# Layer 0's experts: the order of TensorE's work over the tiles, and rows in buffers of their own

**Trace summary.** How to read it: one execution, slowest core, us unless ns; L and a number is a source line. 1 busy time by engine, 2 the same in 40 slices (tenths; PEclk the granted TensorE clock), 3 DMA queues, 4 the chain that set the end, 5 groups by cost and what they waited for, 6 DMA issues and landing times. The chain is left out here.

```text
span 3480.4 us, 35055 instructions
## 1 busy us (share of the span) xinstructions
PE 2807.1 (81%) x9605; PEld 1288.5 (37%) x9606; DVE 1461.6 (42%) x2642; ACT 753.4 (22%) x1148; POOL 1206.6 (35%) x865
## 2 busy tenths in 40 slices
PE   5876855799998345437989898796699999999998
PEld 2332321544443122113333333542344444445454
DVE  5999998501110111115565663621223233223232
ACT  3534542200000000002333332200111111111111
POOL 5555555111110011012554632077233333333333
PEclk8989989799999667767999999798799999999999
DMA  5222222110000754552437400155766655665644
GB/s 208 74 64 66 68 60 77 76 44 3 12 12 35 279 184 168 186 164 70 135 87 193 113 1 2 36 193 197 222 141 137 142 109 123 168 152 136 141 92 71
DMA packets 269641, 386.36 MB, mean 111 GB/s; under 512 B 48370, under 2 KB 163891, under 8 KB 269554
## 3 DMA queue, kind: packets, MB, share of 16 engines
q1 hardware_dynamic: 211234, 243.23, 21.8%
q0 software_dynamic: 58320, 142.02, 17.8%
HBM read 237.38 MB, written 160.53 MB: 114 GB/s over the span
## 5 line engine op out<-in xcount | busy, mean ns | idle before, releaser
L1724 PE MATMUL e_psg<-e_wgu,e_xsT 128*128 x1280 | 591.9, 605 | 30.5 <-SPq L1570 16.1
L1603 POOL DMA_INDIRECT out_x<-e_yo,e_dest x160 | 254.3, 1589 | 646.1 <-DMA out_x<-e_yo,e_dest 490.6
L547 PE MATMUL ps_y<-hc,ident 128*128 128x512 f32 x512 | 266.5, 654 | 159.3 <-POOL hc L269 158.7
L269 POOL TENSOR_TENSOR hc<-hs,bcst 128x1024 f32<-128x1024 f32 x128 | 300.3, 2346 | 234.0 <-DVE ps_b L444 234.0
L734 POOL DMA_INDIRECT slots_in<-r_xn,scat x192 | 187.7, 978 | 436.9 <-DVE r_xn L840 377.6
L1724 PEld LDWEIGHTS e_psg<-e_wgu,e_xsT 128*128 128x128 f32 x1280 | 232.2, 191 | 274.1 <-issue 272.6
L1740 PE MATMUL e_pso<-e_wd,e_hT 128*128 x640 | 300.8, 592 | 0.7 <-DVE e_hT L1668 0.7
L450 DVE TENSOR_TENSOR_SCAN hs<-dA,ps_b 128x1024 f32<-128x1024 f32 x128 | 292.6, 2286 | 15.3 <-ACT dA L367 11.0
L1673 DVE TENSOR_TENSOR e_h<-e_psg,e_sg 128x256 f32<-128x256 f32 x160 | 67.9, 424 | 546.3 <-ACT e_sg L1633 546.3
L975 PE MATMUL r_ps_g<-r_xnT,r_wg 128*128 (+1 forms) x480 | 220.7, 603 | 0.0
L994 PE MATMUL r_ps_t<-r_wd,r_h 128*128 128x512 f32 x480 | 209.6, 597 | 11.3 <-DVE r_h L806 11.3
(11 more groups left out here) (343 smaller groups left out, 3665.1 us busy)
## 6 DMA issues: line engine op xcount, KB each, us to landing
e_xs<-slots_in POOLq DMA_DIRECT2D x160, 272.0 KB, 5.0
slots_in<-zeros SPq DMA_DIRECT2D x160, 256.0 KB, 2.3
bcst<-bc_rows SPq DMA_DIRECT2D x128, 256.0 KB, 4.1
e_wd<-in_wd SPq DMA_DIRECT2D x64, 512.0 KB, 9.4
e_wg<-in_wg SPq DMA_DIRECT2D x16, 1408.0 KB, 6.3
e_wu<-in_wu SPq DMA_DIRECT2D x16, 1408.0 KB, 10.6
e_wgu<-in_wg SPq DMA_DIRECT2D x32, 512.0 KB, 5.9
e_wgu<-in_wu SPq DMA_DIRECT2D x32, 512.0 KB, 7.2
```

The source lines that it names most:

```text
L269: pool.tensor_tensor(hc[:, it % 2, half(h), :], hs[:, it % 2, half(h), :], bc(bcst[:, q, 1, :], 1, HB), ALU.mult).then_inc(sem["hc"], 1)
L547: i = pe.matmul(ps_y[:, t, :], c["ident"][:, :], hc[:, it % 2, t, :], start=False, stop=False, skip_group_check=True)
L1603: pool.indirect_dma_start(out[:, :], bass.IndirectOffsetOnAxis(dest[:, q, 0:1], 0), yo[:, q, :], None, bounds_check=T + P - 1, oob_is_err= ...
L1724: j = pe.matmul(ps_g[:, q % 2, :], xsT[:, q % 2, k, :], wgu[:, bass.ds(e % RING, 1), k, :], start=k == 0, stop=k == KH - 1)
```

**Old kernel.**

| | before |
|---|---|
| median of 3 runs | 3475.96 us (3472.8 to 3483.15) |
| profiled execution: its own time | 3481.95 us |
| profiled execution: span | 3480.4 us |
| PE busy over the span | 2807.1 us (81%) |
| layer 0's experts, first load issued to the attention's first load | 1124.8 to 1550.4 us |

**Task.**

```python
def _L0_ffn_ref(hidden_states, Wr, Wg, Wu, Wd, Wsg, Wsu, Wsd, Wse):
    E, K = (32, 4); F = 352; CAP = 64          # H = 512
    ...                                        # routing: sel, posc, valid, w
    xe = jnp.zeros((E, CAP, h), x.dtype).at[sel, posc].add(x[tok] * valid[:, None])
    g = silu(jnp.einsum('ech,ehf->ecf', xe, Wg))
    u = jnp.einsum('ech,ehf->ecf', xe, Wu)
    ye = jnp.einsum('ecf,efh->ech', g * u, Wd)
    y_pair = ye[sel, posc] * (w * valid)[:, None]
    out = shared.at[tok].add(y_pair)
```

**Change tried.** TensorE's order in a step becomes `up(t)`, `turn_rows(t+1)`, the key work, `turn_hidden(t)`, `down(t)`. VectorE's order follows it, and ScalarE empties tile t in its own step. The rows get four buffers and four semaphores of their own; the load of the rows of tile t+1 is issued ahead of the weights of tile t. `turn_rows` waits for the rows alone, and `up` waits for the weights. In the attention stage GpSimd issues its three adding loads of `x` behind the first token scale.

```diff
--- before.py
+++ after.py
@@ -1031,6 +1031,7 @@
     FR = F0 - 2 * P
     TILES = E // 2
     RING = 3
+    XR = RING + 1
     HR = 3
     f3 = "p a b -> p (a b)"
     assert 2 * CAP == P
@@ -1045,7 +1046,7 @@
         wg = pl.sb("e0_wg", [P, RING, 2, KH, F0])
         wu = pl.sb("e0_wu", [P, RING, 2, KH, F0])
         wd = pl.sb("e0_wd", [P, RING, 2, 3, H])
-        xs = pl.sb("e0_xs", [P, RING, XW])
+        xs = pl.sb("e0_xs", [P, XR, XW])
         xsT = pl.sb("e0_xsT", [P, 2, KH, P])
         sg = pl.sb("e0_sg", [P, F0])
         h = pl.sb("e0_h", [P, 2, F0])
@@ -1087,12 +1088,13 @@
         ps_o = pl.ps("e0_pso", [P, 2, 512])
         ps_a = pl.ps("e0_psa", [P, 2, 512])
         sem = {n: pl.sem0("e0_" + n) for n in (
-            "in0", "in1", "in2", "kin", "qin", "din", "hin", "ctxd1", "maskin", "tr", "xsT", "g", "u", "sg", "h", "htr", "hT",
+            "in0", "in1", "in2", "row0", "row1", "row2", "row3", "kin", "qin", "din", "hin", "ctxd1", "maskin", "tr", "xsT", "g", "u", "sg", "h", "htr", "hT",
             "down", "yo", "out", "preset", "iota", "named", "chosen", "rowed", "dest", "const", "ctxd", "meaned", "centred",
             "full0", "full1", "free0", "free1", "cent", "sq", "var", "rstd", "hn", "scaled", "mixed", "kdm")}
         landed_in = [sem[f"in{q}"] for q in range(RING)]
+        row_in = [sem[f"row{q}"] for q in range(XR)]
         full, free = (sem["full0"], sem["full1"]), (sem["free0"], sem["free1"])
-        LOADS = 7
+        LOADS = 6
         chunks = [(f, P if f < 2 else FR) for f in range(3)]
 
         def bank(name):
@@ -1114,12 +1116,16 @@
 
             @block.sync
             def _(sp):
+                def rows(t):
+                    sp.dma_start(xs[:, t % XR, :], D["xs0"][t * P:(t + 1) * P, :]).then_inc(row_in[t % XR], 16)
+
                 def fetch(t):
                     q = t % RING
                     if t >= RING:
                         sp.wait_ge(sem["down"], t - RING + 1)
                         sp.wait_ge(sem["dest"], t - RING + 1)
-                    sp.dma_start(xs[:, q, :], D["xs0"][t * P:(t + 1) * P, :]).then_inc(landed_in[q], 16)
+                    if t + 1 < TILES:
+                        rows(t + 1)
 
                     for w, name in ((wg, "wg0"), (wu, "wu0")):
                         sp.dma_start(w[:, q, :, :, :].rearrange("p e k f -> p e (k f)"), I[name][2 * t:2 * t + 2, :, :]
@@ -1130,6 +1136,7 @@
                         sp.dma_start(wd[0:FR, q, z, 2, :], I["wd0"][2 * t + z, 2 * P:F0, :]).then_inc(landed_in[q], 16)
 
                 tiled = "(k p) n -> p k n"
+                rows(0)
                 fetch(0)
                 fetch(1)
                 sp.dma_start(wk[:, :, :], I["wkv"][:, 0:H].rearrange(tiled, p=P)).then_inc(sem["kin"], 16)
@@ -1244,8 +1251,6 @@
 
                 for t in range(TILES):
                     gate(t)
-                    if t > 0:
-                        empty(t - 1)
                     if t == 3:
                         act.wait_ge(sem["const"], 11)
                     if 3 <= t < 7:
@@ -1256,7 +1261,7 @@
                         keys(t - 4)
                     if t == 8:
                         dca_keys()
-                empty(TILES - 1)
+                    empty(t)
 
             @block.vector
             def _(dve):
@@ -1278,7 +1283,8 @@
 
                 def addressed(t):
                     q = t % RING
-                    row = xs[:, q, :]
+                    row = xs[:, t % XR, :]
+                    dve.wait_ge(row_in[t % XR], 16 * (t // XR + 1))
                     if t >= RING:
                         dve.wait_ge(sem["yo"], t - RING + 1)
                         dve.wait_ge(sem["out"], 16 * (t - RING + 1))
@@ -1366,13 +1372,14 @@
                 dve.tensor_copy(spare1[:, :], spare_i[:, :]).then_inc(sem["preset"], 1)
                 dve.wait_ge(sem["preset"], 2)
                 turned_rows(0)
+                addressed(0)
                 for t in range(TILES):
+                    product(t)
                     if t + 1 < TILES:
                         turned_rows(t + 1)
-                    if t > 0:
-                        turned_hidden(t - 1)
-                    product(t)
-                    addressed(t)
+                    turned_hidden(t)
+                    if t + 1 < TILES:
+                        addressed(t + 1)
                     if t == 2:
                         dve.wait_ge(sem["kin"], 16 * 3)
                         centre(by_khead(wk[:, :, :]), KC * NH)
@@ -1400,7 +1407,6 @@
                         centre(by_head(bq[:, :]), NH)
                     if t == 12:
                         mixing()
-                turned_hidden(TILES - 1)
 
             @block.tensor
             def _(pe):
@@ -1408,15 +1414,16 @@
                 ident = c["ident"]
 
                 def turn_rows(t):
-                    pe.wait_ge(landed_in[t % RING], 16 * LOADS * (t // RING + 1))
+                    pe.wait_ge(row_in[t % XR], 16 * (t // XR + 1))
                     if t > 0:
                         pe.wait_ge(sem["xsT"], t)
                     for k in range(KH):
-                        i = pe.transpose(ps_x[:, k * P:(k + 1) * P], xs[:, t % RING, k:H:KH], ident[:, :])
+                        i = pe.transpose(ps_x[:, k * P:(k + 1) * P], xs[:, t % XR, k:H:KH], ident[:, :])
                     i.then_inc(sem["tr"], 1)
 
                 def up(t):
                     pe.wait_ge(sem["xsT"], t + 1)
+                    pe.wait_ge(landed_in[t % RING], 16 * LOADS * (t // RING + 1))
                     for ps, w, name in ((ps_g, wg, "g"), (ps_u, wu, "u")):
                         if t > 0:
                             pe.wait_ge(sem["sg"] if name == "g" else sem["h"], t)
@@ -1491,13 +1498,9 @@
 
                 turn_rows(0)
                 for t in range(TILES):
+                    up(t)
                     if t + 1 < TILES:
                         turn_rows(t + 1)
-                    if t > 0:
-                        turn_hidden(t - 1)
-                    up(t)
-                    if t > 0:
-                        down(t - 1)
                     if 3 <= t < 7:
                         key(t - 3)
                     if t == 7:
@@ -1509,8 +1512,8 @@
                         dca_value(0)
                     if t == 9:
                         dca_value(1)
-                turn_hidden(TILES - 1)
-                down(TILES - 1)
+                    turn_hidden(t)
+                    down(t)
 
 
 def expert_stage1(nc, c, I, D, x, ends, out):
@@ -1914,11 +1917,6 @@
 
             @block.gpsimd
             def _(pool):
-                for b in range(1, B):
-                    pool.wait_ge(xin[b], 16)
-                    rows = D["x0"][T + P + b * S:T + P + (b + 1) * S, :].rearrange("(t p) h -> p t h", p=P)
-                    pool.dma_start(x[:, b * TB:(b + 1) * TB, :], rows, accum_op=ALU.add).then_inc(xsum[b], 16)
-
                 def token_scale(b):
                     pool.wait_ge(sem["ve"], b + 1)
                     pool.tensor_tensor(rs[:, b % 2, :], ve[:, :], c["minus_half"][:, 0:TB], ALU.pow).then_inc(sem["rs"], 1)
@@ -1953,6 +1951,10 @@
                         .then_inc(sem["acc"], 1)
 
                 token_scale(0)
+                for b in range(1, B):
+                    pool.wait_ge(xin[b], 16)
+                    rows = D["x0"][T + P + b * S:T + P + (b + 1) * S, :].rearrange("(t p) h -> p t h", p=P)
+                    pool.dma_start(x[:, b * TB:(b + 1) * TB, :], rows, accum_op=ALU.add).then_inc(xsum[b], 16)
                 biased(0)
                 for i in range(NU):
                     b, n, G = i // NQ, i % NQ, i // TB
```

**Estimate beforehand.** Layer 0's experts were taken to be bound by loading and computing taking turns; 152 us from earlier last weights, 12 from the tail and 4 from the attention's start made 168 off 3476, 3308, with slips 3312 us, range 3288 to 3350.

**Effect.** The changed kernel takes 3302.38 us, the median of 4 runs (3293.26 to 3305.33), against 3474.38 us before on the same chip: a ratio of 0.95, 95% interval 0.947 to 0.9531. That is 172 us less.

| stretch | before | after | difference |
|---|---|---|---|
| start to the first load of layer 0's experts | 1124.8 us | 1128.4 us | +3.6 |
| from there to the attention's first load | 425.6 us | 257.6 us | -168.0 |
| from there to the first rows of layer 1's experts | 893.5 us | 887.0 us | -6.5 |
| from there to the end | 1036.5 us | 1030.8 us | -5.7 |
| span | 3480.4 us | 3303.8 us | -176.6 |

The account below looks back on a forecast made before the run.

Parts of the forecast that it names:

- Load and compute took turns before: Layer 0's experts before: only one tile's load under way, a period of 26 us, 10 of work and 16 of load.
- The DMA engines become the limit: Layer 0's experts after: fetches issued while two others are under way, so the DMA engines should never run dry.
- 240 us from the first load to the last weights: Layer 0's experts: loads need 215 us, with scatter-adds 240; last weights near 1365 rather than 1517, 152 us sooner.
- A tail 12 us shorter: Behind the last weights of layer 0's experts: one tile less, about 21 us instead of 33, 12 us more gain.
- TensorE's chain of 12 us, up to 15 with key work: TensorE's work per tile after, longer as the copy of the turned hidden rows, about 1 us, is exposed.
- What the gain was put down to: Layer 0's experts: early transposes wait only for rows and a tile runs to its end before the next.
- The attention's start, 4 us: Attention stage: token scale ready at 1564.1 ran at 1568.2 behind three DMA issues; moving it first gives 4 us.
- slips in tiles with key work: Allowance in layer 0's experts that raised the forecast from 3308 to 3312 us.
- The strongest way to the other side: Loads stay one at a time; only TensorE's longer chain is left, 2 us in 16 tiles, 3508 us; slower: chance 0.02.

**Why the prediction was right, and where it wasn't.**

The prediction was 3312 us (3288 to 3350), the measured time 3302.38. "The stage" below is layer 0's experts, from their first load to the attention's first load: 425.6 us before, 257.6 after. "Key work" is what TensorE also does from the fourth to the tenth tile for the attention that follows. The main cause of the gain is that the next tile's load is under way while TensorE computes. Before, load and compute took turns, 26 us for a tile; after, the DMA engines run without a pause and a tile takes about 14 us. The proof is the changed kernel with one number altered, so that only one tile's load may be under way: order, buffers and semaphores are those of the change, and it took 3496.82 us (one run), 6.9 us more than the kernel before on the same chip, with a stage of 444.1 us.

Point by point:

- **Load and compute took turns before: right.** The prediction read it off one period, 10 us of TensorE's work from 1304.2 to 1314.2, the fetch at 1314.2, work again at 1330.2. With one load at a time given back, TensorE again waited 15.6 us in front of each tile, 214.8 us in all (231.2 before).
- **The DMA engines become the limit: right.** Leaving out 1.44 of each tile's 4.60 MB from the fourth tile on cut the stage by 46.8 us, to 210.8. A stage limited by TensorE would not have moved. Those loads were worth 64 us of DMA time (224 us against 160 for all the stage's loads); the rest of it wasn't gained, as TensorE's chain became the limit, busy for 23.6 us in windows of 25.
- **240 us from the first load to the last weights: right in total, and partly by luck.** In the changed kernel the last tile's gate products start at 1367.6 us, 239.2 us behind the first fetch. Errors cancel in it. The loads needed 224 us of DMA time for their 77.70 MB (347 GB/s, against the 362 before that the sum was made with), not 215. The scatter-adds, the DMAs that add a tile's result into the tokens' rows, took 20 us and not 25, and they ran partly at the same time as the loads instead of after them: 224 and 20 are 244 us, in a stretch of 239.
- **A tail 12 us shorter: nearly.** The tail is the time from the last weights to the attention's first load. It went from 33.6 us (1516.8 to 1550.4) to 18.4 (1367.6 to 1386.0), 15.2 us less. Where the 3 us more come from isn't shown; the last tile's gate products took 2.59 us in both kernels.
- **TensorE's chain of 12 us, up to 15 with key work: right as a bound on what the load has to cover.** From the start of its gate products to the end of its down products, a tile with key work took 11.6 to 13.7 us, and the share of the 16 DMA engines' time that packets took stayed at 1.04 all the same (above 1 as packets of two queues overlap). At the full clock the chain was shorter, 11.4 us with key work, with the down weights' loads left out.
- **The clock was left out of the sum, and it moved in favour.** In windows of 25 us the granted clock was 0.66 to 0.77 before (1200 to 1500 us), with TensorE busy for 34 to 55% of a window, and 0.86 to 1.00 after (1200 to 1350 us), with TensorE busy for 71 to 87% (1.00 is TensorE's upper level, 2.4 GHz). No run gives it a price of its own; in the stage after, TensorE still waited 57.6 us for weights, so its speed wasn't what set the pace.
- **What the gain was put down to: more than it needs.** The prediction named the two parts of the change together: transposes that wait only for rows, and a tile run to its end before the next, so that "a fetch is then issued while two others are still under way". That is what the changed kernel does (a fetch goes out at 1338.9 us, while the next tile's load has 1.7 us to go and another is behind it), but neither part needed the other. With the rows' buffers alone, in the old order, the ratio to the kernel before was 0.9509 (0.9486 to 0.9533) and the stage took 261.0 us; with the new order alone, the transposes again waiting for all weights, it was 0.9507 (0.9485 to 0.9528) and 259.8 us; with both, 0.95 (0.947 to 0.9531) and 257.6 us. What matters is where a fetch is issued against the load in flight: 5.3 us before that load lands in the first, about 7.7 us before in the second. One other load under way is enough. What the second part adds to the first is small: by one profile of each kernel the stage is 2.2 or 3.4 us shorter with both, and the ratios can't be told apart.
- **The attention's start, 4 us: borne out, not settled.** The token scale runs 13.9 us behind the stage's first load instead of 17.8. With the old start alone put back it was 17.5, and the stretch up to layer 1's experts 893.0 us instead of 887.0; the same stretch varies by 5 us among kernels that are alike there.
- **What else parts the sum from the measurement:** 4 us that the prediction added for slips in tiles with key work, which did not come, and 5.7 us in layer 1's experts, which no edit touched and which vary more than that among kernels that are alike there (1030.8 us after, 1036.5 before, and up to 1041.1 in the others). So the gain beyond the stage is partly chance, and against it the stage itself began 3.6 us later.

The strongest way to the other side was a buffer or semaphore misread, with loads left one at a time and 3508 us. The kernel that does just this took 3496.82 us, on a chip that was 14 us slower: as a price for that case it was about 25 us too high. About half of that is the new order, which cost the stage 18.5 us (444.1 against 425.6) and not the 32 that were allowed; the rest lies outside the stage.

The Trainium skill, "DMA: Bandwidth & Descriptors", section "Where 436 GB/s comes from", puts the memory side at about 358 GB/s for a core. The means are at that level, 362 GB/s before and 347 in the full stretch after, with the scatter-adds beside it, but it is no ceiling here: with the down weights' loads left out, 25 us moved 401 GB/s. A table further up on that page has 425 GB/s for a lone 16 MB transfer; by it the 77.7 MB would take an estimated 183 us, where the changed kernel took 224.

**What to carry to other kernels.**

When an engine's wait names a DMA, look at when that DMA was issued before looking at what waits for it. Here TensorE waited 231.2 us for weights in front of its row transposes. With the wait left at the same line and only the order of the work changed, it waited 64.5 us and nearly the whole gain was there, because the next fetch went out while another load was under way. Several buffers in a ring don't make loads overlap by themselves: count how many are under way at the moment of a landing. Here the answer was none, and either remedy was enough by itself: to end the tile that frees a buffer before waiting for the next tile's weights, or to wait for those weights a step later. The Trainium skill, "DMA: Bandwidth & Descriptors", section "Rules for kernel authors", says to issue a DMA early, compute, and wait for it late; the runs agree, with 444.1 us for layer 0's experts when one load is under way at a time and 257.6 us for the same program issuing it two tiles sooner.

**What the runs showed of the hardware.**

SP, the engine that issues the loads, took longer to issue one when two tiles' loads were already under way. The rows' load took 347 ns to issue in the median before (longest 1135) and 914 ns after (longest 2344); with only one other tile's load under way, in the kernels with one part of the change alone, the median stayed at 347. Single weight loads took up to 3.06 us before and 6.43 us after. The rows of a tile landed 2.8 us behind their issue before, 5.6 and 7.7 us in the kernels with one part, and 15.0 us after, behind weights of earlier tiles; as the rows come a tile ahead, no transpose waited for them after the first. These lines are the rows' loads in the kernel after, with durations of the issue (min, median, max), and then the time from issue to landing:

```profile
L1120 SPq DMA_DIRECT2D e_xs<-slots_in x16: 352/914/2344, 1128.4 to 1325.4; - x16
...
DMA to landing us min/median/max: 2.9/15.0/17.2
```

The same bytes cost slightly more DMA time when the queue never ran dry: 78.75 MB took 227 us in the changed kernel and, with one load at a time, 49.9% of 440 us, 220 us. Whether the scatter-adds that ran beside the loads are the reason isn't shown.

The loads weren't all alike. The down weights, in rows of 2 KB, made up the 18.8 MB whose loads, left out, freed 64 us of DMA time, 295 GB/s by that difference; what was left, mostly gate and up weights in rows of 5.6 KB, moved at 368 GB/s (58.90 MB in 160 us).
